# Spare TensorE products in four stretches of a two-layer transformer kernel

**Profiler page.** One profiled execution on the slowest core, in us unless ns is written; L12 is line 12 of the kernel. 1 busy time (PEld: TensorE's weight loads), 2 busy tenths in 40 slices (PEclk: granted clock), 3 DMA queues, 4 the chain that ended last, 5 costly groups with the idle time before them and its releaser, 6 DMA issues. The chain is left out here.

```text
span 669.7 us, 14659 instructions; the slowest of 8 cores (656.7 to 669.7 us)
## 1 busy us (share of the span) xinstructions
PE 612.2 (91%) x5189; PEld 386.2 (58%) x5189; DVE 455.6 (68%) x1348; ACT 390.0 (58%) x1002; POOL 186.3 (28%) x261
## 2 busy tenths in 40 slices
PE   4789999999997899999957999999999978998996
PEld 2635565655553666666632456656655546668785
DVE  3598888888852688888878877787888524362412
ACT  2606676677775477777730466766666634674531
POOL 6312405023060476767720050060000009000000
PEclk9977999999999799999965699999999985697999
DMA  4799272493725000000001115406300016000000
GB/s 135 158 205 166 61 166 77 122 245 83 195 68 134 1 2 2 1 2 2 1 2 44 29 54 135 86 19 165 76 2 1 2 46 207 1 1 1 1 1 12
DMA packets 30777, 45.47 MB, mean 68 GB/s; under 512 B 10590, under 2 KB 17638, under 8 KB 30704
## 3 DMA queue, kind: packets, MB, share of 16 engines
q1 hardware_dynamic: 29752, 44.21, 27.5%
q10 hardware_dynamic: 952, 0.32, 0.2%
HBM read 34.12 MB, written 10.00 MB: 66 GB/s over the span
## 5 line engine op out<-in xcount | busy, mean ns | idle before, releaser
L1046 ACT ACTIVATE x_probs<-x_act_ps 128x400 f32<-128x400 f32 (+1 forms) x384 | 179.0, 505 | 72.4 <-PE x_act_ps L892 68.2
L863 PE MATMUL x_dve_ps<-x_k_st,x_q_st 96*100 96x512 bf16 (+1 forms) x384 | 152.8, 409 | 11.2 <-DVE x_o_ps L1100 5.1
L1111 DVE CUSTOM_DVE_ANT_0 x_piece_masked<-x_dve_ps,x_mask_q 100x512 bf16<-100x512 f32 (+1 forms) x192 | 117.7, 656 | 27.1 <-PE x_dve_ps L863 24.6
L892 PE MATMUL x_act_ps<-x_q_st,x_k_st 102*128 102x200 bf16 (+1 forms) x768 | 129.4, 252 | 1.9 <-ACT x_probs L1046 1.2
L1114 DVE TENSOR_REDUCE x_max_parts<-x_dve_ps 100x1 f32<-100x512 f32 (+1 forms) x192 | 114.8, 651 | 19.2 <-PE x_dve_ps L863 17.0
L892 PEld LDWEIGHTS x_act_ps<-x_q_st,x_k_st 102*128 102x128 bf16 (+1 forms) x768 | 69.4, 99 | 62.2 <-ACT x_probs L1046 10.9
L906 PE MATMUL x_o_ps<-x_probs,x_v 128*18 128x200 f32 x1536 | 84.0, 336 | 2.2 <-ACT x_probs L1046 1.9
L863 PEld LDWEIGHTS x_dve_ps<-x_k_st,x_q_st 96*100 96x100 bf16 x384 | 49.5, 129 | 37.4 <-DVE x_max_parts L1114 14.1
L888 PE MATMUL x_act_ps<-x_mask_k,ident_bf 128*128 128x400 bf16 x192 | 65.1, 339 | 0.5 <-ACT x_q_st L1037 0.5
L906 PEld LDWEIGHTS x_o_ps<-x_probs,x_v 128*18 128x18 f32 x1536 | 35.6, 97 | 35.6 <-ACT x_probs L1046 21.6
L1603 ACT ACTIVATE cell_probs<-cell_s_ps,cell_neg_top 100x100 f32<-100x100 f32 x192 | 50.7, 354 | 0.2 <-DVE cell_neg_top L1656 0.2
(11 more groups left out here) (259 smaller groups left out, 1010.4 us busy)
## 6 DMA issues: line engine op xcount, KB each, us to landing
x_k_st<-x_k_dram SPq DMA_DIRECT2D x42, 361.0 KB, 7.3
x_k_dram<-x_k_parts SPq DMA_DIRECT2D x24, 361.0 KB, 5.5
x_ctx_raw<-in_ctx SPq DMA_DIRECT2D x8, 704.0 KB
x_k_st<-x_k_dram SPq DMA_DIRECT2D x12, 180.5 KB, 4.8
moe_w<-in_L_ffn_w SPq DMA_DIRECT2D x1, 2048.0 KB, 9.5
x_q_st<-x_q_dram SPq DMA_DIRECT2D x36, 50.0 KB, 2.2
x_q_dram<-x_q_par SPq DMA_DIRECT2D x6, 150.0 KB, 2.1
cell_Wq<-in_L_ffn_Wq SPq DMA_DIRECT2D x1, 384.0 KB
```

The source lines that it names most:

```text
L863: nc.tensor.matmul(dve_bank(("max", n, i))[0:S, 0:w], q_st[r][0:SPLIT, h // 2, (h % 2) * S:(h % 2) * S + S], k_st[r][0:SPLIT, h // 2, c0:c ...
L892: mm = nc.tensor.matmul(out[:, t * 2 * S:(t + 1) * 2 * S], k_st[r][0:FOLD, pair0 + t, ch * P:ch * P + k], q_st[r][0:FOLD, pair0 + t, :], s ...
L1046: nc.scalar.activation(probs[i % (2 * GROUP)][0:k, :], act_bank(("exp", n, i))[0:k, 0:4 * S], ACT.Exp, scale=SCALE).then_inc(xs.exp_out, 1)
L1111: nc.vector.tensor_tensor_reduce(piece_masked[:, i % 2, 0:w], piece, mask_q[:, c0:c0 + w], 1.0, LEAST, ALU.add, ALU.max, max_parts[:, h, j ...
```

**Starting point.**

| | us |
|---|---|
| time, median of 3 runs (666.12 to 670.66) | 670.56 |
| the profiled execution's own time | 671.41 |
| its span on the slowest core, core 2 | 669.7 |
| spans of cores 0, 1, 6, 7 | 656.7, 657.7, 658.6, 660.2 |
| spans of cores 3, 4, 5 | 664.8, 662.3, 666.0 |
| busy on core 2: TensorE, VectorE, ScalarE, GpSimd | 612.2, 455.6, 390.0, 186.3 |

**Task.**

```python
x = x + jnp.tanh(g_xattn[0]) * _L0_xattn_ref(_layernorm(x, axis=-1), ctx_1024, ...)
x = x + jnp.tanh(g_ffn[0]) * _L0_ffn_ref(_layernorm(x, axis=-1), ...)
x = x + jnp.tanh(g_xattn[1]) * _L1_xattn_ref(_layernorm(x, axis=-1), ctx_1024, ctx_1024, mask_SxS2_bk0, ...)
x = x + jnp.tanh(g_ffn[1]) * _L1_ffn_ref(_layernorm(x, axis=-1), ...)

# cross-attention, one layer
dots = jnp.einsum('bhnd,bhmd->bhnm', q, k) * SCALE
attn = jax.nn.softmax(dots, axis=-1)
out = jnp.einsum('bhnm,bhmd->bhnd', attn, v)

# mixture
scores = jnp.where(causal, scores, jnp.finfo(scores.dtype).min)
attn = jax.nn.softmax(scores, axis=-1)
...
for e in range(E):
    gate_e = jnp.sum(jnp.where(top_i == e, top_w, 0.0), axis=-1)
    he = jax.nn.gelu(xf @ w1[e] + b1[e])
    out = out + gate_e[:, None] * (he @ w2[e] + b2[e])
```

**Patch.** A helper issues a given number of products of the bf16 identity (128 x 128) with 480 columns of a constant tile into a bank that holds nothing at that time; nobody reads the results. It is called after each of the maxima pieces 14 to 29 of a layer's opening stretch (one product each), around the last three small products of layer 1's cross-attention (3, 5, 2 and 2), in the mixture's opening steps (3, 3 and 4), ahead of the scores of its first six units (3 each), and in six steps at the end of its attention (3 each). In layer 0 the products wait until the bank has been read, and at the end of the mixture's attention until its last copy is done. The wait for the exponentials of two units earlier now stands ahead of the wait for the spread keys.

```diff
--- before.py
+++ after.py
@@ -495,6 +495,13 @@
                      ).then_inc(self.ones_in[r], 16)
 
 
+def keep_running(nc, sh, bank, count):
+
+    for _ in range(count):
+        nc.tensor.matmul(bank[:, 0:5 * SPLIT], sh.ident_bf[:, :], sh.pick[:, 0, 0:5, :].rearrange("d p r -> d (p r)"),
+                         start=True, stop=True)
+
+
 def cross_attention(nc, ctx, sh, A, layer, xs, following):
 
 
@@ -591,7 +598,7 @@
                 return [(b - 1, VALUES - 1)] if b > lo else []
             return [(b, (s - GROUP - 1) // GROUP)]
 
-        SUMS = 1
+        SUMS, RUNNING = 1, 14
 
         def maxima_at(b, s):
 
@@ -941,6 +948,10 @@
                             exp_piece(b, s)
                         for n, i in maxima_at(b, s):
                             max_piece(n, i)
+                            if not runs(b) and i >= RUNNING:
+                                if layer == 0:
+                                    pe.wait_ge(xs.prep_out, 2 * PREP)
+                                keep_running(nc, sh, act_ps[2], 1)
                         if runs(b):
                             for n, i in values_at(b, s):
                                 values(n, i)
@@ -992,9 +1003,14 @@
                 for b in range(lo - 1, hi):
                     turn(b)
                 values(hi - 1, VALUES - 1)
+                idle = (3, 5, 2, 2) if layer == 1 else (0, 0, 0, 0)
+                keep_running(nc, sh, act_ps[0], idle[0])
                 out_transpose(hi - 1)
+                keep_running(nc, sh, act_ps[0], idle[1])
                 out_back(hi - 1)
+                keep_running(nc, sh, act_ps[0], idle[2])
                 out_product(hi - 1)
+                keep_running(nc, sh, act_ps[0], idle[3])
 
             @block.scalar
             def _(act):
@@ -2081,8 +2097,10 @@
                     part, b, g = i // GB, i % GB, a.slot
                     if i == 0:
                         pe.wait_ge(out[0], count0(a, "query") + 1)
+                    after(pe, exp_done, u - 1)
+                    if u < 6:
+                        keep_running(nc, sh, s_ps[i % 2], 3)
                     pe.wait_ge(k_ready, u + 1)
-                    after(pe, exp_done, u - 1)
                     bank = s_ps[i % 2][0:S, 0:UH * S]
                     nc.tensor.matmul(bank, qT[g][:, b * S:b * S + S],
                                      k_bd[g][:, b, UH * part:UH * part + UH, :].rearrange("d h k -> d (h k)"),
@@ -2122,6 +2140,9 @@
                         outputs(*used)
                     stage(a.plus(1), i)
                     if a.n == GROUPS:
+                        if 5 <= i < 11:
+                            pe.wait_ge(t_out, GROUPS * UNITS)
+                            keep_running(nc, sh, t_ps[1], 3)
                         first_experts(i)
 
                 def first_experts(i):
@@ -2189,6 +2210,9 @@
                 nc.tensor.transpose(t_ps[0][:, 0:HIDDEN], b1_rows[:, :], sh.ident[0:HIDDEN, 0:HIDDEN]).then_inc(b1_ready, 1)
                 for s in range(UNITS):
                     stage(Group(0, 0, 0), s)
+                    if s in (1, 2):
+                        keep_running(nc, sh, s_ps[0], 3)
+                keep_running(nc, sh, s_ps[0], 4)
                 pe.wait_ge(b1_ready, 2)
                 pe.wait_ge(mw.made, mw.MADE)
                 pe.wait_ge(ready, READY)
```

**Forecast.** The prediction took the clock to bind the kernel: core 2 gains 11 us in the mixture and net 1 us per layer in the maxima, 13 us; slowest core about 12: 670.6 - 12 = 658.6, say 658.5 us, range 649 to 667.

**Effect.** Change in run time: -1.1%.

The changed kernel takes 663.59 us (median of 7 runs, 663.13 to 664.37), the kernel before in the same runs 670.66 us. The ratio is 0.989, with a 95% interval of 0.987 to 0.991: 1.1% faster. Each ratio here leaves out the runs that took over 1.5% more than the fastest of their kernel, or in which one die of four cores was over 1% longer than the other at a lower clock.

A forecast was written before the change was run, and what follows sets the result against it.

The forecast's parts named there:

- At half clock a unit takes 1.86 instead of 1.05 us; 11 us back for 14 units.: Mixture's attention, core 2: the first 14 or so of 32 units would run at full clock, giving back 11 us.
- 1.5 us were taken off: Deduction of 1.5 us for spare products ending after their gap, in the first six units and at the attention's end.
- Some 1.5 us for the mixture's projections at half clock.: Mixture's projections ahead of the units, core 2: full clock instead of half would give some 1.5 us.
- Spare products in those gaps should keep the clock up: Where the attention ends and the mixture begins: spare products in TensorE's idle gaps should keep its clock up.
- recovered early: Core 0 in the mixture's first steps: already granted clock 1.00 over 560:579, where core 2 had 0.50.
- Core 0 gains some 5 us: Whole kernel: core 0 gains only some 5 us, core 2 falls by 13 us, the slowest core by about 12 us.
- Net 1 us for each layer: Maxima stretches: spare products cost some 1.5 us, the exponentials behind start at full clock, worth 2 to 3 us.

**Why the prediction came out as it did.**

**The main cause.** The kernel got 1.1% faster because no core runs the mixture's first 16 units at half clock for long any more. Before, the slowest core (core 2) stayed at half clock for 34.1 us from the end of the cross-attention on, and needed 44.5 us from the first to the last maximum of the mixture's attention; with the change it needs 37.3 us. The metric is the slowest of eight cores, and in each of 21 further runs of the kernel before at least one core had a mean clock of 0.926 or less, the value of those with a long stretch in the profile.

A gap in TensorE's work is needed for such a stretch, as the clock falls there, but it does not make a core slow. Every core of the kernel before fell to half clock in that gap. Five of the eight were back 13.7 us later, at a price of some 2 us (37.1 to 37.6 us from the first to the last maximum, against 35.4 us on cores that kept the clock and had no spare products ahead of the first units). Whether a core was one of the others went with when its mixture started: of the 32 cores of four kernels whose mixture starts at half clock, the 28 whose first product came up to 2.07 us after the clock's fall took the short way, and the four at 2.17 us or later the long one.

Two parts of the change each end the long stretches by themselves. The products from the last steps of the cross-attention to the mixture's sixth unit keep the clock from falling (with them alone 664.1 us); in the changed kernel it is these that act, as the clock falls on no core there. Those of the maxima stretches leave the gap and the fall as they were and move the mixture's start to a better moment (with them alone 662.5 us). That a shift is enough is shown by fifteen spare products put into the kernel before at a place where TensorE was busy and at the full clock anyway: they took it from 672.3 to 667.4 us. With nine in their place, single cores took 677 to 678 us in five of ten runs.

**The direction and the range** (649 to 667 us, faster) held: 663.6 us. The fall was 7.1 us where 12 us were forecast, and that it lies in the range owes something to luck: the gain on the slow core was put too high, and the losses on the fast cores were not foreseen.

**"At half clock a unit takes 1.86 instead of 1.05 us; 11 us back for 14 units."** Right in kind: in a window of 19 us in the mixture's attention (560 to 579 us) core 2 issues 158 products where it issued 92. Too large in size: from the first to the last maximum it gained 7.2 us. The two lengths of a unit were those of single rows; from the 7th to the 17th maximum a unit took 1.73 us on core 2 before and 1.19 us after, which gives back 0.54 and not 0.81 us. And the spare products, for all of which 1.5 us were taken off, cost 1.5 us ahead of the first six units alone (left out, with the clock held, those units take 6.7 instead of 8.2 us), and 2.4 us more at the end of the attention.

**"Some 1.5 us for the mixture's projections at half clock."** Wrong: from the last product of the cross-attention to the mixture's first maximum it took 8.6 us on core 2 before and takes 8.4 us now, as on core 0 before, whose clock was down there too. At half clock TensorE is done early enough: on core 2 before the keys were there at 551.8 us, and GpSimd, which spreads them, first took the second group's norm, for which it waited for VectorE:

```profile
552.80 0.70 POOL L80 TENSOR_TENSOR moe_ln_rstd<-moe_ln_var,minus_half 100x2 f32<-100x2 f32 x1 [1.84 <-DVE moe_ln_var L102]
553.46 1.00 POOL L2008 TENSOR_TENSOR moe_k_bd<-moe_kT,head 128x200 f32<-128x200 f32 x2
```

**"Spare products in those gaps should keep the clock up"**, taken for the only way to the gain. This is the step that failed. Filling the gaps is a way to the gain and not the only one. The maxima stretches were given 1 us for each layer; their products alone, with the gaps open and the clock down as before, brought the whole gain (662.5 us). I took core 0 for a core that had "recovered early", without asking what made the difference between it and core 2, which ran the same code with the same gaps.

**"Core 0 gains some 5 us", so the slowest falls by 12.** Wrong: core 0 lost 4.6 us, and the time of the slowest core fell by 7 us. The fast cores of before pay in three places. The first maxima piece comes 2 us later on core 0 (34.7 and not 32.7 us); no cause was looked for. Then the products at the end of the mixture's attention cost 2.4 us against a core that kept its clock (61.0 and 63.4 us from the last maximum to the experts' last product); left out, they change nothing in the time, since five of eight cores then lose 1.7 us to a short fall of the clock. And layer 0's cell costs 1.8 us: its stretch takes 139.1 us on seven cores after and on one before, and 137.1 to 137.7 us on the others. Nothing is changed in the cell. On each core that takes 139 us the clock falls 16.1 to 16.4 us ahead of layer 1's first maxima piece, on the others 13.2 to 13.8 us ahead, so the end of the cell runs at half clock for longer. What makes it fall earlier there was not tried by itself.

**The maxima.** "Net 1 us for each layer": in layer 0 the stretch got 0.4 us longer and the next 48 exponentials 1.1 us shorter (medians of the cores, 17.8 to 18.2 and 40.7 to 39.7 us). In layer 1 the two together are 0.6 us shorter (68.95 to 68.34 us). The gain within the stretches is thus some two thirds of the 1 us forecast.

How the maxima's products come to move the mixture's start against the clock's fall by some tenths of a microsecond was not isolated. That it happened is in the traces: with them alone the latest core started 2.06 us after the fall, without them three of eight started 2.25 us after it or later. The shift arises between the clock's last rise, soon after layer 1's first exponential, and the mixture's first product: the clock's fall comes 167.25 us after that rise on all 16 of these cores, and the work took 169.5 us or more on the three and takes at most 169.3 us with the products.

**What to carry to other kernels.**

When the slowest of several cores sets the time and all run the same code, compare a slow core with a fast one before explaining the slow one: here both had the gap, and its timing against the clock differed. Before crediting the filled gap alone with a clock's return, put spare work where TensorE is busy anyway; if the time falls too, a shift is enough. Spare products are not free: fifteen took 3.0 us at the full clock, 0.2 us each, and 18 of them cost 1.5 us in one place and 2.4 us in another. So test each place by leaving it out; here the 32 products of the maxima stretches gave a better time alone (662.5 us) than all 90 (663.6 us). A gain from a shift holds for this timing only: nine products in place of fifteen brought the slow cores back.

**What the runs showed of the hardware.**

TensorE can be busy and yet stay at half clock: before, core 2 was busy for 18.95 of 19 us at a granted clock of 0.50. The Trainium skill, "TensorE: Matmul & The Clock Gate", section "What's actually happening", gives the full clock to an engine that has been busy; by the busy time of the profile that did not hold in this stretch, and the measurement decides.

A difference of 0.1 us in when the mixture starts against the clock's fall (2.07 and 2.17 us) stood between 13.7 and 23.9 us at half clock on two cores of one run, with the same 26 products in the first 11 us of the mixture. The same section of the Trainium skill says that the chip's activity window is "free-running — it doesn't reset when your kernel starts". The traces agree with that: in the kernel before and in that with the maxima's products alone the clock fell 167.25 us after its last rise on all 16 cores, while the mixture started 0.22 to 2.40 us after the fall.

The clock fell in gaps that look harmless. In the run without spare products ahead of the first six units it fell on five cores and held on three, and without those at the end of the attention it again fell on five and held on three, each time in the same code.
